# A top-2 expert mixture on one core: router matmuls in column halves, output bank copied by ScalarE and finished by GpSimd

## The chip, the cores and the metric

The program runs on one core of one Trainium2 chip. The metric is the device time of one execution in microseconds; three executions of the kernel before took 2134.59, 2137.79 and 2138.93 us, and their median, 2137.79 us, is the time to beat. The engines are named as the profile names them: PE is TensorE (PEld its weight loads), DVE is VectorE, ACT is ScalarE, POOL is GpSimd, and SP is SyncE, which here only issues DMAs.

## The reference, cut to what matters

The input is an image batch of 4 x 64 channels x 128 x 128. Four residual blocks follow each other: a wavelet mixer, an expert-choice layer, four directional scans of a convolution, and last a mixture of 8 experts of which each token takes 2. The change touches only the last one:

```
t = to_tokens(x)                              # 4 x 16384 tokens of 64 channels
u = layernorm(t)
probs = softmax(u @ router_w + router_b)      # 8 experts
top_p, top_i = top_k(probs, 2); top_p /= sum(top_p)
out[n] = sum over the 2 chosen e of top_p * (u @ expert_w[e] + expert_b[e])
x = x + from_tokens(out)                      # the residual
```

## The kernel before, in words

The first three blocks take some 1655 us and are left alone. The last block is `top2_mixture`. It cuts the image into 64 chunks; a chunk is 128 partitions (64 channels of two neighbouring rows) by 512 tokens. Two chunks, i = 0 and 1, make a step, so there are 32 steps t and some more in which the pipeline fills and empties. One step on each engine works on several steps' data at once:

- POOL adds the scan's output to x in place (`x3`, L1621), two adds a step. It also does the small steps of the router: `weigh` (L1639, L1641), `scale` (L1626, L1628), `split` (L1652 to L1655) and `lower` (L1634).
- PE multiplies each chunk with a matrix that centres it and carries the router's weights (`tiles`, L1504, fp32): x is the stationary operand, 128 columns wide, and 144 columns move. There are four such parts a step, two into `bankA` and two into `bankB`. ACT reads them (`read_tiles`, L1580, L1582) for variance and logits.
- DVE picks the two best experts of each token in eleven small instructions, `choose` 0 to 10 (L1708 to L1740). Of these, 1 (L1711), 3, 4, 6 (L1728) and 8 read two tensors from SBUF; 0, 2, 5 (L1725), 7, 9 and 10 read one. Several of them wait for a POOL instruction, and POOL waits for them in turn.
- PE turns the gates (`turn_gates`, L1513), ACT copies them to SBUF (`copy_gates`, L1598, L1599), and PE spreads them over partitions (`broadcast`, L1525, into one of two banks `pg`).
- DVE multiplies gates and tokens (`z_of`, L1685), eight products Z of 128x1024 a step, each read from `pg` in PSUM and `nd` in SBUF. PE multiplies them with the experts (`experts`, L1539), which add up in the bank `po[i]`. An expert matmul has a stationary operand of 64 columns and writes one half of the 128 output partitions, so two of them, h = 0 and 1, fill both halves.
- DVE adds `po[i]` and x into `yo[i]` (`y_of`, L1692), two a step, and SP stores `yo[i]` (`store_y`, L1473).

Each engine runs its list in the order in which the code writes it, and semaphores join the lists. PE's loop goes over p = 0 to 3: a tile part, two broadcasts (with the two bias matmuls L1532 ahead of each at p = 0 and 2), `turn_gates` at p = 0 and 2, and then two units of experts; so every tile part stands right behind expert matmuls. PE's `broadcast` of unit q waits until Z of unit q - 2 is done, since there are two `pg` banks, and `biases` waits until `y_of` has emptied the bank. The slots of DVE's small work are set by hand:

```
if now(t - 4) and q == 1:
    y_of(t - 4, 1)
if now(t - 1):
    for n in {1: (0,), 3: (1, 2, 3, 4), 5: (5,), 7: (6, 7, 8)}.get(q, ()):
        choose(t - 1, n)
if now(t - 3) and q == 5:
    y_of(t - 3, 0)
```

Of the kernel before, what the change touches and what calls it, by code (L numbers as in the profile page):

```python
# [1387 lines left out]
def top2_mixture(nc, g, a, y_out):  # L1388
# [14 lines left out]
    with ExitStack() as ctx:  # L1403
# [20 lines left out]
        s = {n: m.sem(n) for n in (  # L1424
            "x3", "tiledA", "tiledB", "readA", "readB", "lnv", "rstd", "logits",
            "logits_used", "scaled", "shifted", "lowered", "exp", "chosen", "weighed", "inverse", "gates",
            "turned", "gcopied", "bcast", "z", "zmm", "y")}
        chain, pool_chain, act_chain = (m.sem(n) for n in ("chain", "pchain", "achain"))
        Xv = g.X[:].rearrange("p (s n) -> p s n", s=2)
        x_dst = y_out.rearrange("b c (j t) w -> b t c j w", t=2)  # L1430
# [2 lines left out]
        def xview(t, i):  # L1433

            k, u = divmod(t, 2)
            at = (2 * u + i) * HP * WP + k * (JR * WP)
            return Xv[:, :, at:at + JR * WP]
# [11 lines left out]
        def now(t):  # L1449

            return 0 <= t < PAIRS

        with nc.Block() as block:
            @block.sync
            def _(sp):
                def next_x2(n):
                    wait(sp, s["x3"], n - 3)
                    load_x2(sp, g, n)

                def copy_tokens(t, i):  # L1460
                    n = 2 * t + i
                    wait(sp, s["x3"], n + 1)
                    wait(sp, s["z"], (n - 3) * EP)
                    for h in range(2):
                        for half in range(2):
                            sp.dma_start(nd[t % 2][i][half * C:half * C + C, h, :].rearrange("p (v n) -> p v n", v=2),
                                         xview(t, i)[h * C:h * C + C]).then_inc(nd_in[t % 2][i], 16)

                def store_y(t, i):
                    k, u = divmod(t, 2)  # L1470
                    wait(sp, s["y"], 2 * t + i + 1)
                    for h in range(2):
                        sp.dma_start(x_dst[2 * u + i, h][:, k * JR:k * JR + JR, :],  # L1473
                                     yo[i][h * C:h * C + C].rearrange("p (j w) -> p j w", j=JR)
                                     ).then_inc(y_st[i], 16)

                for t in range(STEPS):
                    if now(t + 2):
                        next_x2(2 * t + 4)
                    if now(t - 4):  # L1480
                        store_y(t - 4, 1)
                    if now(t - 1):
                        copy_tokens(t - 1, 0)
                    if now(t + 2):
                        next_x2(2 * t + 5)
                    if now(t - 3):
                        store_y(t - 3, 0)
                    if now(t - 1):
                        copy_tokens(t - 1, 1)
                for i in range(2):  # L1490
                    sp.wait_ge(y_st[i], 16 * 2 * PAIRS)

            @block.tensor
            def _(pe):
                def tiles(t, i, part):

                    n = 2 * t + i
                    wait(pe, s["x3"], n + 1)
                    bank, t0, done, free = order[part]
                    wait(pe, s[free], n)  # L1500
                    if bank is bankB:
                        wait(pe, s["gcopied"], n - 4)
                    for v in range(2):
                        last = pe.matmul(bank[:, v * TW:v * TW + TW], xview(t, i)[:, t0 // 2, v * P:v * P + P], rx[:],  # L1504
                                         start=True, stop=True)
                    last.then_inc(s[done], 1)

                def turn_gates(t, i, read):
# [19 lines left out]

                def biases(t, i, part):
                    if part == 0:  # L1530
                        wait(pe, s["y"], 2 * t + i - 1)
                    pe.matmul(po[i][:], bias[PLAIN, part], gT[i][PLAIN], start=(part == 0), stop=False,  # L1532
                              skip_group_check=True)

# [28 lines left out]
            @block.scalar  # L1563
            def _(act):
                load_ln_exp(nc, act)

                def read_tiles(t, i):

                    n = 2 * t + i
                    if i == 0:  # L1570
                        wait(act, s["lnv"], t)
                        wait(act, s["logits_used"], t)
                    for bank, t0, done, free in order:
                        wait(act, s[done], n + 1)
                        rows = (i * TILES + t0) * 2
                        tv = bank[:, 0:2 * TW].rearrange("p (t x) -> p t x", t=2)
                        for v in range(2):
                            for h in range(2):
                                r = rows + 2 * v + h
                                act.activation(tv[:, v, h * C:h * C + C], tv[:, v, h * C:h * C + C], ACT.Square,  # L1580
                                               accum_out=V[:, r:r + 1]).then_inc(act_chain, 1)
                        act.activation(L0[:, rows:rows + 4, :].rearrange("p (t h) e -> p t (h e)", h=2),  # L1582
                                       tv[:, :, P:TW], ACT.Copy).then_inc(s["logits"], 1)
                        act.wait_ge(act_chain, (n + 1) * 8 - (0 if t0 else 4))
                        act.wait_ge(s["logits"], 2 * n + (2 if t0 else 1))
                        settle(act, s[free])

                def rstd(t):
                    act.activation(LV[:], V[:], ACT.Ln, bias=g.eps[:, 1:2], scale=1.0 / C).then_inc(s["lnv"], 1)
                    wait(act, s["gates"], t - 1)  # L1590
                    act.wait_ge(s["lnv"], t + 1)
                    act.activation(R[t % 2][:], LV[:], ACT.Exp, scale=-0.5).then_inc(s["rstd"], 1)

                def copy_gates(t, i):
                    n = 2 * t + i
                    wait(act, s["turned"], n + 1)
                    wait(act, s["zmm"], (n - 1) * EP)
                    act.activation(gT[i][0:C], bankB[0:C, :], ACT.Copy)  # L1598
                    act.activation(gT[i][C:C + 2 * G2], bankB[0:2 * G2, :], ACT.Copy).then_inc(s["gcopied"], 1)  # L1599

                for t in range(STEPS):
                    near, ex = t - 2, t - 3
                    if now(ex):
                        copy_gates(ex, 1)
                    if now(t - 1):
                        wait(act, s["shifted"], t)
                        act.activation(EX[:], L[:], ACT.Exp).then_inc(s["exp"], 1)
                    if now(t):
                        read_tiles(t, 0)
                    if now(near):  # L1610
                        copy_gates(near, 0)
                    if now(t):
                        read_tiles(t, 1)
                        rstd(t)

            @block.gpsimd
            def _(pool):
                def x3(t, i):
                    wait(pool, x2_in[t % 2][i], (t // 2) * 16 + 16)
                    xv = xview(t, i).rearrange("p v (j w) -> p v j w", j=JR)  # L1620
                    pool.tensor_tensor(xv, natural(x2[t % 2][i][:]), xv, ALU.add).then_inc(s["x3"], 1)  # L1621

                def scale(t):
                    wait(pool, s["rstd"], t + 1)
# [33 lines left out]
                x3(0, 0)  # L1658
                x3(0, 1)
                for t in range(STEPS):  # L1660
                    if now(t - 2):
                        weigh(t - 2)
                    if now(t - 1):
# [2 lines left out]
                        split(t - 2)  # L1666
                    if now(t - 1):
                        lower(t - 1, 1, "shifted")
                        pool.wait_ge(chain, (t - 1) * LINKS + 5)
                    if now(t + 1):  # L1670
                        x3(t + 1, 0)
# [6 lines left out]
            def _(dve):  # L1678
                def z_of(t, q):
# [3 lines left out]
                    if ep == 0:  # L1683
                        wait(dve, nd_in[t % 2][i], (t // 2 + 1) * ND_SEM)
                    dve.tensor_tensor(Z[q % 4][:], pg[q % 2][:].rearrange("p (h n) -> p h n", h=2), nd[t % 2][i][:],  # L1685
                                      ALU.mult).then_inc(s["z"], 1)

                def y_of(t, i):
                    n = 2 * t + i
                    wait(dve, s["zmm"], (n + 1) * EP)  # L1690
                    wait(dve, y_st[i], t * 32)
                    dve.tensor_tensor(natural(yo[i][:]), po[i][:].rearrange("p (v j w) -> p v j w", v=2, j=JR),  # L1692
                                      xview(t, i).rearrange("p v (j w) -> p v j w", j=JR), ALU.add
                                      ).then_inc(s["y"], 1)

                def choose(t, n):

# [44 lines left out]
                for t in range(STEPS):  # L1742
                    for q in range(UNITS):
                        if now(t - 3):
                            z_of(t - 3, q)
                        if now(t - 2) and q == 0:
                            choose(t - 2, 9)
                            choose(t - 2, 10)
                        if now(t - 4) and q == 1:
                            y_of(t - 4, 1)  # L1750
                        if now(t - 1):
                            for n in {1: (0,), 3: (1, 2, 3, 4), 5: (5,), 7: (6, 7, 8)}.get(q, ()):
                                choose(t - 1, n)
                        if now(t - 3) and q == 5:
                            y_of(t - 3, 0)


class Shared:
# [91 lines left out]
```

## Time and profile before

| what | value |
|---|---|
| three runs, us | 2134.59, 2137.79, 2138.93 (median 2137.79) |
| span of the profiled execution, us | 2135.2 |
| busy share of the span | PE 95%, PEld 72%, DVE 56%, ACT 47%, POOL 24% |
| the mixture | from about 1655 us to the end, some 480 us |

The profile is that of one execution; of it only the span is given, 2135.2 us, which lies 2.6 us below the median of the three runs and between the fastest and the median. A span begins with the first and ends with the last recorded instruction or transfer. The busy shares are averages over four blocks with different limits, so they say little of the last one; the views that follow are therefore taken inside the mixture. Times in a timeline are microseconds from the start of the span. PE's records are matmul passes: an fp32 matmul leaves two records, and a row with x8 holds four matmuls.

### The profile page before, as it was taken

Reading aid. Unit: us, or ns where it says so; the run is one execution under the profiler, and the core shown is the slowest. Engines: PE = TensorE matmul, PEld = TensorE weight load, DVE = VectorE, ACT = ScalarE, POOL = GpSimd, SP = SyncE. Lnnn points to the kernel's source line nnn. Section 1 sums busy time; section 2 is a strip of 40 time slices with the busy share of each in tenths; the row PEclk is TensorE's granted clock in tenths of the full one; section 3 lists DMA queues with packets and bytes.
Section 4 is the critical chain, followed back from the end, with each engine's and each line's share of the span. In section 5 each row is a group of like instructions: output and inputs, shape, how many; then the busy total and the mean of one; then the engine's idle time right before and its main releaser. Section 6 shows DMA issues by size and latency. Waiting matters only on the chain. (4 is left out here: it accounts for less than half of the span.)

```text
span 2135.2 us, 40582 instructions
## 1 busy us (share of the span) xinstructions
PE 2023.2 (95%) x14414; PEld 1528.4 (72%) x14414; DVE 1193.0 (56%) x2548; ACT 1005.2 (47%) x2815; POOL 511.6 (24%) x622
## 2 busy tenths in 40 slices
PE   6999992699999989999999999999999799999998
PEld 3555551377777779999999999999999444444443
DVE  5777778666666653222222222232222599999998
ACT  4666664334444423333344444444444545455452
POOL 4555543222222210000000000000000554555541
PEclk9999996599999999999999999999999799999999
DMA  4955541223223210000000000000000466655653
GB/s 117 242 164 169 163 144 50 68 87 99 90 90 99 86 36 1 0 0 0 0 4 0 0 0 0 20 0 0 0 0 0 114 153 149 153 151 149 153 137 90
DMA packets 192672, 159.04 MB, mean 74 GB/s; under 512 B 25848, under 2 KB 159000, under 8 KB 192536
## 3 DMA queue, kind: packets, MB, share of 16 engines
q1 hardware_dynamic: 190840, 156.89, 26.4%
q8 instruction: 61, 1.00, 0.2%
q0 software_dynamic: 512, 0.53, 0.1%
q14 instruction: 75, 0.61, 0.1%
q10 hardware_dynamic: 1184, 0.00, 0.0%
HBM read 56.70 MB, written 67.11 MB: 58 GB/s over the span
## 5 line engine op out<-in xcount | busy, mean ns | idle before, releaser
L1208 PE MATMUL s_ps<-g_ring,g_T 128*128 128x128 f32 x7620 | 855.7, 274 | 8.5 <-DVE g_ring L1255 8.5
L1208 PEld LDWEIGHTS s_ps<-g_ring,g_T 128*128 128x128 f32 x7620 | 854.6, 192 | 9.2 <-DVE g_ring L1255 9.1
L1244 DVE SCALAR_TENSOR_TENSOR g_ring<-s_ps,s_xs 128x128 f32<-128x128 f32 x508 | 148.7, 293 | 418.3 <-PE s_ps L1208 418.3
L1685 DVE TENSOR_TENSOR tm_Z<-tm_pg,tm_nd 128x1024 f32<-128x1024 f32 x256 | 301.9, 1211 | 22.9 <-PE tm_pg L1525 22.5
L1307 ACT ACTIVATE g_X<-g_ring 128x256 f32<-128x256 f32 x254 | 172.3, 678 | 296.0 <-DVE g_ring L1244 296.0
L1539 PE MATMUL tm_po<-tm_Z,g_wexp 128*64 128x512 f32 x1024 | 249.2, 608 | 0.0
L1291 ACT ACTIVATE g_X<-g_ring 64x256 f32 x256 | 106.9, 418 | 205.5 <-DVE g_ring L1244 203.3
L1244 DVE SCALAR_TENSOR_TENSOR g_ring<-s_ps,g_X 128x128 f32<-128x128 f32 x254 | 74.4, 293 | 210.6 <-PE s_ps L1208 210.6
L1621 POOL TENSOR_TENSOR g_X<-g_x,g_X 128x512 f32<-128x512 f32 x64 | 82.9, 1298 | 349.7 <-POOLq L1184 286.0
L1302 ACT ACTIVATE s_xs<-g_X 128x256 f32<-128x256 f32 x254 | 161.3, 636 | 0.6 <-PEq L1184 0.6
L1539 PEld LDWEIGHTS tm_po<-tm_Z,g_wexp 128*64 128x64 f32 x1024 | 62.5, 137 | 109.9 <-issue 108.1
L1330 POOL MEMSET g_zero<- 128x1 f32 x1 | 0.1, 98 | 578.2 <-POOLq L1184 578.2
L1598 ACT ACTIVATE tm_gT<-tm_bankB 64x512 fp32r<-64x512 f32 x64 | 37.8, 591 | 202.0 <-PE tm_bankB L1513 202.0
L1004 PEld LDWEIGHTS af_ps<-g_yh,g_Tlo 128*128 128x128 f32 x635 | 85.0, 190 | 66.8 <-DVE g_yh L1115 54.3
L533 POOL TENSOR_TENSOR wm_sql<-g_X,wm_sqh 128x512 fp32r<-128x512 f32 x64 | 89.1, 1393 | 132.9 <-DVE wm_sqh L568 131.6
L1004 PE MATMUL af_ps<-g_yh,g_Tlo 128*128 128x256 f32 x635 | 111.5, 306 | 5.9 <-DVE g_yh L1115 4.2
L1115 DVE SCALAR_TENSOR_TENSOR g_yh<-af_ps,g_X 128x256 fp32r<-128x256 f32 x127 | 54.1, 426 | 90.4 <-PE af_ps L1008 87.7
L1008 PE MATMUL af_ps<-g_yl,g_Thi 128*128 128x256 f32 x635 | 99.2, 288 | 0.0
L1004 PE MATMUL af_ps<-g_yh,g_Thi 128*128 128x256 f32 x635 | 98.0, 285 | 0.0
L1525 PE MATMUL tm_pg<-tm_gT,g_sel 32*128 32x512 f32 x512 | 96.2, 449 | 1.2 <-DVE tm_Z L1685 1.1
L1008 PEld LDWEIGHTS af_ps<-g_yl,g_Thi 128*128 128x128 f32 x635 | 86.6, 192 | 0.0
L1004 PEld LDWEIGHTS af_ps<-g_yh,g_Thi 128*128 128x128 f32 x635 | 86.1, 190 | 0.0
(273 smaller groups left out, 2887.7 us busy)
## 6 DMA issues: line engine op xcount, KB each, us to landing
tm_nd<-g_X SPq DMA_DIRECT2D x256, 128.0 KB, 2.4
g_X<-in_x SPq DMA_DIRECT2D x128, 128.0 KB, 2.9
x1s<-g_X SPq DMA_DIRECT2D x64, 256.0 KB, 2.1
x1tok<-g_X SPq DMA_DIRECT2D x64, 256.0 KB, 2.5
g_x<-x2s SPq DMA_DIRECT2D x64, 256.0 KB, 2.9
y<-tm_yo SPq DMA_DIRECT2D x128, 128.0 KB, 2.5
g_X<-x1s SPq DMA_DIRECT2D x32, 256.0 KB, 2.8
x2s<-g_X SPq DMA_DIRECT2D x32, 256.0 KB, 2.0
```

What stands on the lines that cost most here:

```text
L533: pool.tensor_tensor(sq_lo[:], sq[c % 2], sq_hi[:].bitcast(F32), ALU.subtract).then_inc(s["parts"], 1)
L1004: pe.matmul(out, t[:, d * P:d * P + P], g.yh[:, :, d:d + 64], start=(t is g.Tlo and d == 0), stop=False)
L1008: last = pe.matmul(out, g.Thi[:, d * P:d * P + P], g.yl[:, :, d:d + 64], start=False, stop=(d == ND - 1))
L1208: last = pe.matmul(out, g.T[i][:, d * P:d * P + P], g.ring[(u - 1) % RING][:, images(c), d:d + 64], start=(d == 0), stop=(d == ND - 1))
L1244: dve.scalar_tensor_tensor(g.ring[n % RING][:, images(c), inner], conv, 0.0, x[:, images(c)], ALU.max, ALU.add).then_inc(y_ready[c], 1)
L1291: last = act.activation(dst.rearrange("p b j w -> p b (j w)"), src, ACT.Copy)
L1302: act.activation(xs[n % RING][:], line(*place(n)), ACT.Copy).then_inc(staged, 1)
L1307: act.activation(line(*place(n)), g.ring[n % RING][:, :, inner], ACT.Copy).then_inc(stored, 1)
L1525: last = pe.matmul(pg[q % 2][:, h * N:h * N + N], sel[rows, at:at + 2].rearrange("p e c -> p (e c)"), gT[i][rows], start=True, stop=True)
L1539: last = pe.matmul(po[i][h * C:h * C + C, :], wexp[:, ep], Z[q % 4][:, h], start=False, stop=(ep == EP - 1), skip_group_check=True)
L1621: pool.tensor_tensor(xv, natural(x2[t % 2][i][:]), xv, ALU.add).then_inc(s["x3"], 1)
L1685: dve.tensor_tensor(Z[q % 4][:], pg[q % 2][:].rearrange("p (h n) -> p h n", h=2), nd[t % 2][i][:], ALU.mult).then_inc(s["z"], 1)
```

## The change

Three things are done in `top2_mixture`. (1) `tiles` issues each router matmul as two with 64 stationary columns, h = 0 and 1, each writing one half of the bank's partitions. (2) `y_of` leaves DVE. In its place ACT copies the bank `po[i]` to `yo[i]` (`evict`), and POOL adds x to `yo[i]` in place about half a step later (`add_residual`). PE's `biases` waits for the copy and not for the sum. (3) SP's two stores of a step are both for step t - 4 now, chunk 0 first, each in the slot in which the other one stood.

```
                     for v in range(2):
-                        last = pe.matmul(bank[:, v * TW:v * TW + TW], xview(t, i)[:, t0 // 2, v * P:v * P + P], rx[:],
-                                         start=True, stop=True)
+                        for h in range(2):
+                            at = v * P + h * C
+                            last = pe.matmul(bank[h * C:h * C + C, v * TW:v * TW + TW],
+                                             xview(t, i)[:, t0 // 2, at:at + C], rx[:], start=True, stop=True)
                     last.then_inc(s[done], 1)
...
                 def biases(t, i, part):
                     if part == 0:
-                        wait(pe, s["y"], 2 * t + i - 1)
+                        wait(pe, s["evicted"], 2 * t + i - 1)
...
+                def evict(t, i):
+                    wait(act, s["zmm"], (2 * t + i + 1) * EP)
+                    wait(act, y_st[i], t * 32)
+                    act.activation(natural(yo[i][:]), po[i][:].rearrange("p (v j w) -> p v j w", v=2, j=JR), ACT.Copy
+                                   ).then_inc(s["evicted"], 1)
+
                 for t in range(STEPS):
                     near, ex = t - 2, t - 3
+                    if now(t - 4):
+                        evict(t - 4, 1)
                     if now(ex):
                         copy_gates(ex, 1)
...
                     if now(t):
                         read_tiles(t, 0)
+                    if now(ex):
+                        evict(ex, 0)
                     if now(near):
                         copy_gates(near, 0)
...
+                def add_residual(t, i):
+                    wait(pool, s["evicted"], 2 * t + i + 1)
+                    pool.tensor_tensor(natural(yo[i][:]), natural(yo[i][:]),
+                                       xview(t, i).rearrange("p v (j w) -> p v j w", j=JR), ALU.add
+                                       ).then_inc(s["y"], 1)
...
                 for t in range(STEPS):
+                    if now(t - 4):
+                        add_residual(t - 4, 0)
                     if now(t - 2):
                         weigh(t - 2)
...
                     if now(t - 1):
                         lower(t - 1, 1, "shifted")
+                    if now(t - 4):
+                        add_residual(t - 4, 1)
+                    if now(t - 1):
                         pool.wait_ge(chain, (t - 1) * LINKS + 5)
                     if now(t + 1):
                         x3(t + 1, 0)
...
                     if now(t - 4):
-                        store_y(t - 4, 1)
+                        store_y(t - 4, 0)
                     if now(t - 1):
                         copy_tokens(t - 1, 0)
                     if now(t + 2):
                         next_x2(2 * t + 5)
-                    if now(t - 3):
-                        store_y(t - 3, 0)
+                    if now(t - 4):
+                        store_y(t - 4, 1)
```

What the lists of two engines look like in the steady part of the mixture, in words of the built programs (`tm_chain` is the semaphore that DVE's `choose` instructions raise, `tm_chosen` the one of the last of them). POOL before, from the end of `split` to the next `weigh`:

```order
L1655 TENSOR_TENSOR tm_gp<-tm_GG,tm_gp 128x16x16 [waits tm_pchain]
L1634 TENSOR_TENSOR tm_L<-tm_L,tm_m 128x128 [waits tm_chain]
L1621 TENSOR_TENSOR g_X<-g_x_10,g_X 128x2x256 [waits g_x2i10,tm_chain]
L1634 TENSOR_TENSOR tm_L<-tm_L,tm_m 128x128 [waits tm_chain]
L1621 TENSOR_TENSOR g_X<-g_x_11,g_X 128x2x256 [waits g_x2i11]
L1639 TENSOR_TENSOR tm_F<-tm_F 128x128 [waits tm_chosen]
```

The same stretch of POOL in the changed program (line numbers are 12 to 18 higher there):

```order
L1673 TENSOR_TENSOR tm_gp<-tm_GG,tm_gp 128x16x16 [waits tm_pchain]
L1652 TENSOR_TENSOR tm_L<-tm_L,tm_m 128x128 [waits tm_chain]
L1637 TENSOR_TENSOR tm_yo<-tm_yo,g_X 128x2x256 [waits tm_evicted]
L1633 TENSOR_TENSOR g_X<-g_x_10,g_X 128x2x256 [waits g_x2i10,tm_chain]
L1652 TENSOR_TENSOR tm_L<-tm_L,tm_m 128x128 [waits tm_chain]
L1633 TENSOR_TENSOR g_X<-g_x_11,g_X 128x2x256 [waits g_x2i11]
L1637 TENSOR_TENSOR tm_yo<-tm_yo,g_X 128x2x256 [waits tm_evicted]
L1657 TENSOR_TENSOR tm_F<-tm_F 128x128 [waits tm_chosen]
```

The two new adds, L1637, stand in the two places where POOL then waits for `choose`: ahead of the first `x3`, and ahead of `weigh`.

DVE before, from the fourth product of a step to the last `choose`:

```order
L1711 SCALAR_TENSOR_TENSOR tm_A<-tm_L,g_rev 128x128 [waits tm_shifted]
L1714 TENSOR_REDUCE tm_m<-tm_A 128x16 [waits tm_chain]
L1718 TENSOR_TENSOR tm_F<-tm_A,tm_m 128x128 [waits tm_chain,tm_gates]
L1722 SCALAR_TENSOR_TENSOR tm_L<-tm_F,tm_L 128x128 [waits tm_chain,tm_exp]
L1685 TENSOR_TENSOR tm_Z<-tm_pg,tm_nd 128x1024 [waits tm_nd11,tm_zmm,tm_bcast]
L1685 TENSOR_TENSOR tm_Z<-tm_pg,tm_nd 128x1024 [waits tm_zmm,tm_bcast]
L1725 TENSOR_REDUCE tm_m<-tm_L 128x16 [waits tm_chain]
L1692 TENSOR_TENSOR tm_yo<-tm_po,g_X 128x2x256 [waits tm_yst0,tm_zmm]
L1685 TENSOR_TENSOR tm_Z<-tm_pg,tm_nd 128x1024 [waits tm_zmm,tm_bcast] x2
L1728 SCALAR_TENSOR_TENSOR tm_A<-tm_L,g_rev 128x128 [waits tm_lowered]
```

And in the changed program:

```order
L1726 SCALAR_TENSOR_TENSOR tm_A<-tm_L,g_rev 128x128 [waits tm_shifted]
L1729 TENSOR_REDUCE tm_m<-tm_A 128x16 [waits tm_chain]
L1733 TENSOR_TENSOR tm_F<-tm_A,tm_m 128x128 [waits tm_chain,tm_gates]
L1737 SCALAR_TENSOR_TENSOR tm_L<-tm_F,tm_L 128x128 [waits tm_chain,tm_exp]
L1708 TENSOR_TENSOR tm_Z<-tm_pg,tm_nd 128x1024 [waits tm_nd11,tm_zmm,tm_bcast]
L1708 TENSOR_TENSOR tm_Z<-tm_pg,tm_nd 128x1024 [waits tm_zmm,tm_bcast]
L1740 TENSOR_REDUCE tm_m<-tm_L 128x16 [waits tm_chain]
L1708 TENSOR_TENSOR tm_Z<-tm_pg,tm_nd 128x1024 [waits tm_zmm,tm_bcast] x2
L1743 SCALAR_TENSOR_TENSOR tm_A<-tm_L,g_rev 128x128 [waits tm_lowered]
```

Only `y_of` is gone; `choose` and the products keep their order.

## Rows read from the trace of the kernel before

**Rows 1.** The page's 40 slices: busy tenths of PE.

```profile
PE   6999992699999989999999999999999799999998
```

**Rows 2.** Busy time in a stretch: engines, granted clock (PEclk), DMA share, GB/s.

```profile
1840.00:1880.00 40.00, 40.00 (x220) 17.54 (x219) 37.22 (x63) 19.96 (x126) 20.78 (x36) 1.00 0.61 150
```

**Rows 3.** Timeline of DVE over one step: start us, us, instruction, idle before.

```profile
1855.55 1.23 DVE L1685 TENSOR_TENSOR tm_Z<-tm_pg,tm_nd 128x1024 f32<-128x1024 f32 x1 [0.58 <-PE tm_pg L1525]
...
1858.25 0.68 DVE L1692 TENSOR_TENSOR tm_yo<-tm_po,g_X 128x512 f32<-128x512 f32 x1
1858.84 0.28 DVE L1708 TENSOR_REDUCE tm_m<-tm_L 128x16 f32<-128x128 f32 x1
...
1861.30 0.28 DVE L1711 SCALAR_TENSOR_TENSOR tm_A<-tm_L,g_rev 128x128 f32<-128x128 f32 x1
...
1864.87 0.28 DVE L1725 TENSOR_REDUCE tm_m<-tm_L 128x16 f32<-128x128 f32 x1
1865.06 0.68 DVE L1692 TENSOR_TENSOR tm_yo<-tm_po,g_X 128x512 f32<-128x512 f32 x1
1865.76 2.36 DVE L1685 TENSOR_TENSOR tm_Z<-tm_pg,tm_nd 128x1024 f32<-128x1024 f32 x2
1868.03 0.28 DVE L1728 SCALAR_TENSOR_TENSOR tm_A<-tm_L,g_rev 128x128 f32<-128x128 f32 x1
...
1869.52 1.23 DVE L1685 TENSOR_TENSOR tm_Z<-tm_pg,tm_nd 128x1024 f32<-128x1024 f32 x1 [0.56 <-PE tm_pg L1525]
```

**Rows 4.** Timeline of POOL over the same step.

```profile
1860.18 0.41 POOL L1634 TENSOR_TENSOR tm_L<-tm_L,tm_m 128x128 f32<-128x128 f32 x1
1862.77 1.30 POOL L1621 TENSOR_TENSOR g_X<-g_x,g_X 128x512 f32<-128x512 f32 x1 [2.18 <-DVE tm_L L1722]
...
1865.59 1.30 POOL L1621 TENSOR_TENSOR g_X<-g_x,g_X 128x512 f32<-128x512 f32 x1
1869.04 0.45 POOL L1639 TENSOR_TENSOR tm_F<-tm_F 128x128 f32<-128x128 f32 x1 [2.15 <-DVE tm_F L1734]
```

**Rows 5.** Timeline of PE: experts, the tile part behind them, the bias matmul.

```profile
1855.67 1.94 PE L1539 MATMUL tm_po<-tm_Z,g_wexp 128*64 128x512 f32 x8
1857.53 0.76 PE L1504 MATMUL tm_bankA<-g_rx,g_X 128*128 128x144 f32 x4
1858.22 0.49 PE L1532 MATMUL tm_po<-tm_gT,g_bias 32*128 32x512 f32 x1
```

**Rows 6.** Timeline of the weight loads over the same stretch.

```profile
1855.66 0.20 PEld L1539 LDWEIGHTS tm_po<-tm_Z,g_wexp 128*64 128x64 f32 x4 [0.37 <-issue]
1856.15 0.14 PEld L1539 LDWEIGHTS tm_po<-tm_Z,g_wexp 128*64 128x64 f32 x2 [0.29 <-issue]
1856.58 0.14 PEld L1539 LDWEIGHTS tm_po<-tm_Z,g_wexp 128*64 128x64 f32 x2 [0.28 <-issue]
...
1857.53 0.54 PEld L1504 LDWEIGHTS tm_bankA<-g_rx,g_X 128*128 128x128 f32 x4 [0.81 <-issue]
```

**Rows 7.** Weight loads and matmuls in the wavelet block, half-width L432 behind half-width L425.

```profile
200.16 0.36 PEld L432 LDWEIGHTS wm_lg<-g_X 128*64 128x64 f32 x4
...
200.39 1.02 PE L432 MATMUL wm_lg<-g_X 128*64 128x512 f32 x4
```

**Rows 8.** Timeline early in the mixture, POOL and DVE; then L1728: durations ns min/median/max.

```profile
1671.93 1.29 POOL L1621 TENSOR_TENSOR g_X<-g_x,g_X 128x512 f32<-128x512 f32 x1
...
1672.01 1.36 DVE L1728 SCALAR_TENSOR_TENSOR tm_A<-tm_L,g_rev 128x128 f32<-128x128 f32 x1 [1.45 <-POOL tm_L L1634]
...
L1728 DVE SCALAR_TENSOR_TENSOR tm_A<-tm_L,g_rev x32: 278/282/1362, 1672.0 to 2105.6; 128x128 f32<-128x128 f32 x32
```

**Rows 9.** Durations by source line, ns min/median/max.

```profile
L1621 POOL TENSOR_TENSOR g_X<-g_x,g_X x64: 1288/1298/1306, 1659.6 to 2075.3; 128x512 f32<-128x512 f32 x64
...
L485 ACT ACTIVATE g_X<-wm_xc x64: 597/597/600, 17.9 to 313.9; 128x512 f32<-128x512 f32 x64
...
L1655 POOL TENSOR_TENSOR tm_gp<-tm_GG,tm_gp x32: 729/736/740, 1677.6 to 2110.0; 128x256 fp32r<-128x256 f32 x32
```

More of the change, by code:

```diff
@@ L1426, in top2_mixture @@
             "logits_used", "scaled", "shifted", "lowered", "exp", "chosen", "weighed", "inverse", "gates",
-            "turned", "gcopied", "bcast", "z", "zmm", "y")}
+            "turned", "gcopied", "bcast", "z", "zmm", "evicted", "y")}
         chain, pool_chain, act_chain = (m.sem(n) for n in ("chain", "pchain", "achain"))
@@ L1686, in z_of @@
                                       ALU.mult).then_inc(s["z"], 1)
[L1688 to L1694, printed above, removed]
                 def choose(t, n):
@@ L1748, in _ @@
                             choose(t - 2, 10)
-                        if now(t - 4) and q == 1:
-                            y_of(t - 4, 1)
                         if now(t - 1):
@@ L1753, in _ @@
                                 choose(t - 1, n)
-                        if now(t - 3) and q == 5:
-                            y_of(t - 3, 0)
 class Shared:
```

## The prediction, written before the changed kernel ran

> **What bounds the kernel now.** The change lies in the mixture, so I began with the page's 40 slices: PE is busy in nine tenths of nearly every slice [rows 1], the mixture being slices 32 to 40. That is an average with other blocks ahead of it, so the next view was the busy time in a stretch of 40 us of the mixture's steady part [rows 2]: PE 40.00 us of 40.00, DVE 37.22, ACT 19.96, POOL 20.78, at a granted clock of 1.00 (the upper level, 2.4 GHz). PE is the bound there, DVE stands 7% behind it, and ACT and POOL have half their time free. Then the timeline of DVE over one step: from one first product at 1855.55 to the next at 1869.52 a step is **13.97 us**, and DVE idles once in it, 0.56 us ahead of the first product, for PE's broadcast [rows 3]. An instruction of DVE starts some 0.08 us before the one in front of it is over (the pair at 1865.76 takes 2.36 us, two single ones 1.23 each), so with no wait the product could have come 0.64 us sooner: DVE needs 13.33 us a step. The reader is to see that PE can be made faster by at most 0.64 us a step before DVE sets the pace, and that whatever makes DVE later then counts in full.
>
> **PE: column halves.** What a tile part costs is read between the experts ahead of it and the bias behind it. The weight loads show four expert matmuls (x8) as four pairs of passes, both halves together: the first pair takes 0.49 us (1855.66 to 1856.15), the others 0.43 (1856.15 to 1856.58) [rows 6], so they end at 1855.66 + 0.49 + 3 x 0.43 = 1857.44. The tile starts at 1857.53, 0.09 later, and the bias at 1858.22, 0.69 after it [rows 5]. A pass of 144 columns at the same rate is 0.43 x 144/512 = 0.12 us, four are 0.48. What is left of 0.69 + 0.09 is 0.30: a turn-round of 0.09 on either side and 0.12 for the first weights, which nothing covers (their load, at 1857.53, starts with the matmul, after 0.81 us without one [rows 6]). Half-width matmuls that follow half-width matmuls pay neither: in the wavelet block L432's weights load at 200.16, 0.23 us ahead of its first matmul at 200.39 and under L425's passes [rows 7]. The changed tile has the same 64 columns as the experts in front of it, and its eight passes should run as four pairs of 0.12 as the experts' do. I take 0.09 + 0.12 = **0.20 us saved per part, 0.80 per step**: PE would need 13.17. Bounds: if the turn-round in front stays, only the first load shrinks, to what half-width weights cost the experts (0.49 - 0.43 = 0.06), and 0.06 is saved per part; if the two halves do not overlap at all, eight passes of 0.12 make the part 0.28 us longer with the other savings kept. I take the upper value, as rows 7 are the nearest case: two different half-width lines in a row.
>
> The Trainium skill, page TensorEngine Tiling (Array Packing), section Performance Considerations, offers column tiling for a stationary operand of at most 64 columns; these have 128, so by that page there is nothing to pack and the sum for PE would be zero, the kernel then ending where the last rival's arithmetic puts it.
>
> **DVE: `y_of` goes.** From start to start it holds DVE 0.59 us (1858.25 to 1858.84) and 0.70 us (1865.06 to 1865.76) [rows 3]: 13.33 - 1.29 = 12.04.
>
> **POOL: two adds come.** The nearest row is `x3`, 1.30 us for an add of the same size and with one interleaved operand [rows 9]. POOL has room: it waits 2.18 us ahead of the first `x3` and 2.15 ahead of `weigh` [rows 4], and these are the two places where the adds go. But what it waits for there are DVE's `choose` 1 to 4 and 6 to 8. So an add runs just when these do, and early in the mixture the trace shows what that costs. POOL's add of 1671.93 to 1673.22 had begun 0.08 us before `choose` 6 (L1728); this took 1.36 us, not 0.28, and ended at 1673.37, 0.15 after the add [rows 8]. Of its 32 instances the median is 0.282 and the greatest 1.362. L1728 and L1711 read two tensors from SBUF; a product Z reads one there, and beside it POOL's adds keep their 1.30 [rows 4, 9]. In steady state POOL never adds while they run, since it waits for them. In the changed list it does, twice a step:
>
> - `choose` 1 (L1711): the add starts when `lower` ends, 1860.18 + 0.41, less the 0.04 by which POOL's follow each other, so it runs from 1860.55 to 1861.85. L1711, at 1861.30 before, is due 0.59 earlier without `y_of`, at 1860.71: inside the add. It would end at 1862.00 and not 1860.99: +1.01.
> - `choose` 6 (L1728), counted from `choose` 5 (1864.87): the second `x3` starts 0.72 after it and the add behind that runs from 1866.85 to 1868.15. L1728 was due at +3.16, now at +2.46, or 1867.33: again inside. It would end at 1868.30 and not 1867.61: +0.69.
>
> DVE then needs 12.04 + 1.01 + 0.69 = **13.74 us a step**, more than PE's 13.17. So I expect DVE to take the lead, PE to wait (its broadcasts stand behind products that are done later), and a step to fall by 13.97 - 13.74 = 0.23 us, not by 0.80. Bounds of an add: no less than `x3`; above, the rate of the slowest two-tensor row of this size class, L1655, 0.736 us for 256 elements and so 1.47 for 512 [rows 9]. I take 1.30, as only the interleaved output differs from `x3`. Each tenth of a microsecond more puts 0.1 on both blocks.
>
> The Trainium skill, page SBUF — State Buffer, section "SBUF: two separate sides", has the same lock: whichever of a GpSimd instruction and a VectorE one with two SBUF inputs starts first holds their common port for the whole instruction. Taken at its word a blocked L1711 or L1728 would begin after the add and end 0.28 behind it, 0.13 later twice a step; by that page a step is an estimated 14.00 us, and the whole about 2139. Rows 8 show 0.15, and the measurement decides.
>
> **What lies beside.** ACT's copy: 0.60 us from PSUM to SBUF at this size [rows 9]; two a step on an engine half idle [rows 2], each in front of a `copy_gates` that waits for PE anyway. Without that cover they would be 1.2 us a step, still not the longest list. PE's bias now waits for the copy of two chunks ago, which is over a whole half step earlier. SP: a store waits for an add, and a token copy behind it waits for the store. The adds end at 1861.85 and 1868.15, the copies are released by the fourth and eighth product, which end at the start of L1711 and of L1728; so a store is ready before the copy behind it could go, and the token buffers are filled two steps ahead. Nothing for either.
>
> **Sum.** 32 steps have experts, 28 of them tiles, products and adds together: 28 x 0.23 = 6.4. The first with experts has no add yet and saves about the 0.6 that DVE allows. At the end ACT's copy, POOL's add and the hand-over (0.60 + 1.30 + 0.1) stand where `y_of` took 0.68: +1.3. In all -6.4 - 0.6 + 1.3 = **-5.7 us**: a span of 2135.2 - 5.7 = 2129.5, and for the median, which is 2.6 above that span, 2137.8 - 5.7 = **2132.1 us**.
>
> **Rivals.**
> - The adds miss `choose`, or the port doesn't bind here. DVE needs 12.04, PE 13.17; but between the first broadcast and the fourth PE still waits for two products with two small instructions between, so I leave 0.1 of the 0.8: 28 x 0.7 = 19.6, with the ends 19, **2119**. For it: ACT and POOL may drift. Against: POOL's list puts the adds exactly there.
> - *Slower*: the interleaved output makes POOL's add longer. The gain is gone at 1.30 + 0.23/2 = 1.42 us. At L1655's rate, 1.47, a step is 13.74 + 0.34 = 14.08: 28 x 0.11 - 0.6 + 1.5 = +4.0, **2141.8**. For it: L1655 writes every other block, and is slower per element than `x3`. Against: it also converts its output, and `x3` reads interleaved at no visible price.
> - The halves save 0.06 or nothing per part, because the turn-round is due to something other than the width. PE at 13.97 - 0.24 = 13.73, level with DVE: **2133**. With nothing saved, 13.97 stays and the end costs 1.3: **2139.1**.
> - The halves run one after the other: 4 x 0.28 a step more, 28 x 1.1 = 31: **2170**. The experts' pairs speak against it.
>
> **Chances.** Forecast 0.50; no block 0.12; longer add 0.15; halves of little use 0.18; halves in series 0.05. About 0.2% (4.3 us) is what a measurement of this kernel tells from no change. Faster by more than that: most of the forecast (0.42), no block (0.12) and a part of the third (0.05), 0.59; within it 0.25; slower 0.16. The range goes from the second case, 2119, to the longer add, 2142; 0.05 to 0.1 lies beyond.
>
> **What would show it.** Right: tile to bias near 0.5 to 0.6 us, with the tile's weights loaded under the experts; L1711's and L1728's successors (L1726, L1743) near 1.0 us and not 0.28, ending 0.15 behind an add; add near 1.30; PE waiting for Z; a step of 13.7. Wrong: those at 0.28 (no block), an add over 1.42, or a tile part as long as before.

## The result, and the profile after

The changed kernel took **2133.09 us**, the median of 11 runs (2128.79 to 2135.95), against 2137.79 us for the kernel before, also of 11 (2133.58 to 2138.93). The ratio is 0.9982, its 95% interval 0.9973 to 0.9990: a gain of 4.7 us by the medians, 0.18% by the ratio, close to the bound that the prediction set between faster and no change. The forecast was 2132.1.

The profiled execution has a span of 2133.4 us, 1.7 less than the one before. Most of the difference between the two gains lies in code that the change does not touch: the first `x3` of the mixture starts at 1662.7 us here and at 1659.6 before, and over the profiles of this case it starts anywhere from 1656.5 to 1662.7. So profiles are compared below from the first `x3` to the end of the last instruction. This stretch took 475.57 us before and takes 470.69 now: **4.88 less**.

The busy times of the stretch that [rows 2] showed, and the products by source line (who waited for them), first of the kernel after:

```profile
1840.00:1880.00 40.00, 39.76 (x270) 18.33 (x266) 38.70 (x57) 24.36 (x134) 27.62 (x41) 1.00 0.60 152
```

```profile
L1708 DVE TENSOR_TENSOR tm_Z<-tm_pg,tm_nd x256: 1160/1216/1225, 1688.7 to 2125.0; 128x1024 f32<-128x1024 f32 x128
its engine sat idle before it (us, times) until:
  PE tm_pg L1527: 9.1, 12
...
who waited for it (us, times):
  PEld tm_po L1541: 18.4, 63
  PEld tm_pg L1527: 14.4, 34
```

And the same view of the kernel before:

```profile
  PE tm_pg L1525: 22.5, 35
who waited for it (us, times):
  PEld tm_pg L1525: 3.2, 4
  PEld tm_po L1539: 1.8, 4
```

The lead has changed hands. Before, DVE sat idle 22.5 us for PE's broadcasts; now it does so for 9.1, and PE's weight loads wait 32.8 us for products (before: 5.0). Not all of that is lost to PE, since a load can wait under the passes ahead of it; what PE loses is read from its starts further down. DVE works 38.70 us of 40, although `y_of` is gone from it. The reader should look for what fills it, in its timeline over one step, from product pair to product pair:

```profile
1852.09 2.35 DVE L1708 TENSOR_TENSOR tm_Z<-tm_pg,tm_nd 128x1024 f32<-128x1024 f32 x2
1854.35 0.96 DVE L1743 SCALAR_TENSOR_TENSOR tm_A<-tm_L,g_rev 128x128 f32<-128x128 f32 x1
...
1858.64 0.27 DVE L1723 TENSOR_REDUCE tm_m<-tm_L 128x16 f32<-128x128 f32 x1
1858.94 2.36 DVE L1708 TENSOR_TENSOR tm_Z<-tm_pg,tm_nd 128x1024 f32<-128x1024 f32 x2
1861.21 1.17 DVE L1726 SCALAR_TENSOR_TENSOR tm_A<-tm_L,g_rev 128x128 f32<-128x128 f32 x1
...
1865.67 0.28 DVE L1740 TENSOR_REDUCE tm_m<-tm_L 128x16 f32<-128x128 f32 x1
1865.87 2.35 DVE L1708 TENSOR_TENSOR tm_Z<-tm_pg,tm_nd 128x1024 f32<-128x1024 f32 x2
1868.13 0.97 DVE L1743 SCALAR_TENSOR_TENSOR tm_A<-tm_L,g_rev 128x128 f32<-128x128 f32 x1
```

POOL's adds in the same step:

```profile
1860.92 1.31 POOL L1637 TENSOR_TENSOR tm_yo<-tm_yo,g_X 128x512 f32<-128x512 f32 x1
...
1867.65 1.31 POOL L1637 TENSOR_TENSOR tm_yo<-tm_yo,g_X 128x512 f32<-128x512 f32 x1
```

A step is 13.78 us (1852.09 to 1865.87). `choose` 1 (L1726) and `choose` 6 (L1743) took 0.28 each before [rows 3]; now they take 1.17 and 0.97. The adds end at 1862.23 and 1868.96, the two operations at 1862.38 and 1869.10: 0.15 and 0.14 behind, as at L1728 in [rows 8]. That this is so in nearly every step is what the durations by source line say (ns, min/median/max), with those of the add and of ACT's copy; of the 32 instances of either operation, 29 take over 0.9 us:

```profile
L1726 DVE SCALAR_TENSOR_TENSOR tm_A<-tm_L,g_rev x32: 281/1165/1314, 1672.0 to 2095.3; 128x128 f32<-128x128 f32 x32
...
L1743 DVE SCALAR_TENSOR_TENSOR tm_A<-tm_L,g_rev x32: 282/968/1362, 1675.1 to 2102.4; 128x128 f32<-128x128 f32 x32
...
L1637 POOL TENSOR_TENSOR tm_yo<-tm_yo,g_X x64: 1287/1298/1310, 1701.8 to 2128.5; 128x512 f32<-128x512 f32 x64
...
L1606 ACT ACTIVATE tm_yo<-tm_po x64: 620/643/652, 1699.6 to 2127.8; 128x512 f32<-128x512 f32 x64
```

PE's side, the part that answers to [rows 5], with the turn behind it, and the next half step:

```profile
1856.04 1.94 PE L1541 MATMUL tm_po<-tm_Z,g_wexp 128*64 128x512 f32 x8
1857.80 0.66 PE L1506 MATMUL tm_bankA<-g_rx,g_X 128*64 128x144 f32 x8
1858.39 0.49 PE L1534 MATMUL tm_po<-tm_gT,g_bias 32*128 32x512 f32 x1
1858.40 0.49 PE L1527 MATMUL tm_pg<-tm_gT,g_sel 32*128 32x512 f32 x2
...
1859.21 0.62 PE L1515 MATMUL tm_bankB<-g_unit,tm_gp 128*64 128x128 f32 x4
...
1865.13 0.50 PE L1534 MATMUL tm_po<-tm_gT,g_bias 32*128 32x512 f32 x1
...
1866.24 0.63 PE L1515 MATMUL tm_bankB<-g_unit,tm_gp 128*64 128x128 f32 x4
```

From experts to tile it is 1.76 us (1.86 before), from tile to bias 0.59 (0.69 before). The weight loads show part of it: the first pair for the tile now starts under the last pair of expert passes. Why the 0.10 us ahead of the tile goes, no row shows.

```profile
1857.38 0.14 PEld L1506 LDWEIGHTS tm_bankA<-g_rx,g_X 128*64 128x64 f32 x2 [0.28 <-issue]
```

So a part costs PE 0.19 to 0.20 us less. What PE does with it is seen behind the bias: from there to the turn it was 0.66 us in both half steps before, as these rows of the kernel before say,

```profile
1858.88 0.63 PE L1513 MATMUL tm_bankB<-g_unit,tm_gp 128*64 128x128 f32 x4
...
1865.21 0.49 PE L1532 MATMUL tm_po<-tm_gT,g_bias 32*128 32x512 f32 x1
...
1865.87 0.63 PE L1513 MATMUL tm_bankB<-g_unit,tm_gp 128*64 128x128 f32 x4
```

and it is 0.82 and 1.11 now: 0.16 + 0.45 = 0.61 us a step in which a broadcast waits for a product, as the greater of the two waits shows in the weight loads:

```profile
1865.81 0.18 PEld L1527 LDWEIGHTS tm_pg<-tm_gT,g_sel 32*128 32x128 f32 x2 [0.39 <-DVE tm_Z L1708]
```

13.78 less 0.61 is 13.17, the need of PE that the prediction named. The page counts this as busy time; only starts against starts show it.

### The profile page after: what moved, and what is told of

It reads as the page before. It is cut to its first block and busy times, and to the rows that moved or that the text cites. A ratio compares the mean times of both kernels' runs of the same rounds, so it can differ in the third digit from the quotient of the medians.

```text
span 2133.4 us, 41670 instructions
## 1 busy us (share of the span) xinstructions
PE 2018.1 (95%) x14926; PEld 1536.1 (72%) x14926; DVE 1198.2 (56%) x2484; ACT 1047.3 (49%) x2879; POOL 592.6 (28%) x686
## 5 line engine op out<-in xcount | busy, mean ns | idle before, releaser
L1527 PE MATMUL tm_pg<-tm_gT,g_sel 32*128 32x512 f32 x512 | 107.6, 470 | 1.4 <-DVE tm_Z L1708 0.9
L1637 POOL TENSOR_TENSOR tm_yo<-tm_yo,g_X 128x512 f32<-128x512 f32 x64 | 83.1, 1298 | 15.7 <-ACT tm_yo L1606 15.7
```

The costliest lines, as they stand in the source:

```text
L1527: last = pe.matmul(pg[q % 2][:, h * N:h * N + N], sel[rows, at:at + 2].rearrange("p e c -> p (e c)"), gT[i][rows], start=True, stop=True)
L1637: pool.tensor_tensor(natural(yo[i][:]), natural(yo[i][:]), xview(t, i).rearrange("p v (j w) -> p v j w", j=JR), ALU.add).then_inc(s["y"], 1)
```

## The experiments

A kernel's median, its number of runs and the ratio to the kernel before (with interval) stand first; the ratio is to runs of the kernel before made beside that run, whose medians were 2137.79 us (the change), 2137.57 (`halves_only`, `offload_only`, `moved_add`, `one_input`) and 2137.01 (the others). It is not the quotient of the medians and differs from it by up to 0.1%. The mixture is the stretch named above, read from each profile; the step is the mean of 28.

| run | median us | ratio | mixture us | step us |
|---|---|---|---|---|
| kernel before | 2137.79 (11) | 1 | 475.57 | 13.98 |
| the change | 2133.09 (11) | 0.9982 [0.9973, 0.9990] | 470.69 | 13.79 |
| halves_only | 2118.05 (6) | 0.9917 [0.9903, 0.9931] | 457.44 | 13.35 |
| offload_only | 2137.35 (12) | 1.0007 [0.9997, 1.0016] | 477.50 | 14.00 |
| moved_add | 2116.11 (5) | 0.9904 [0.9890, 0.9917] | 456.43 | 13.32 |
| one_input | 2130.62 (8) | 0.9971 [0.9958, 0.9985] | 468.72 | 13.72 |
| reduce_copy | 2116.77 (5) | 0.9906 [0.9892, 0.9920] | 456.31 | 13.30 |
| halves_grouped | 2121.93 (4) | 0.9925 [0.9910, 0.9941] | 461.12 | 13.47 |
| split_add | 2120.58 (5) | 0.9919 [0.9905, 0.9933] | 458.77 | 13.38 |
| moved_dve_end | 2116.87 (5) | 0.9908 [0.9894, 0.9922] | 455.58 | 13.32 |

**The change in two parts.** `halves_only` is the kernel before with this edit alone:

```
-                        last = pe.matmul(bank[:, v * TW:v * TW + TW], xview(t, i)[:, t0 // 2, v * P:v * P + P], rx[:],
-                                         start=True, stop=True)
+                        for h in range(2):
+                            at = v * P + h * C
+                            last = pe.matmul(bank[h * C:h * C + C, v * TW:v * TW + TW],
+                                             xview(t, i)[:, t0 // 2, at:at + C], rx[:], start=True, stop=True)
```

> The kernel before with one part of the change alone: the router matmuls as column halves; y_of stays on DVE. My theory (a part costs PE 0.19 us less, DVE needs 13.33 us a step with y_of, and nothing on POOL holds it up): a step of 13.4 us instead of 13.99, so 28 x 0.59 = 16.5 less, and 0.6 for the first step: 2137.8 - 17 = about 2121 us, so some 12 us faster than the whole change. Rival one, the halves are worth only what the whole change gained, since PE had other waits to fill: 2133. Rival two, without the relief of DVE the halves give nothing, because DVE at 93% was already as good as full: 2138, a step of 13.97.

The step fell to 13.35 and the time to 2118.05. The halves alone are worth four times what the whole change gained, with `y_of` still in DVE's list. PE waits little for products there: from bias to turn it is 0.71 and 0.79 us in the two half steps of one step, against 0.66 before, so PE's own need is again 13.35 - 0.18 = 13.17. The second of them:

```profile
1862.07 0.50 PE L1534 MATMUL tm_po<-tm_gT,g_bias 32*128 32x512 f32 x1
...
1862.86 0.63 PE L1515 MATMUL tm_bankB<-g_unit,tm_gp 128*64 128x128 f32 x4
```

`offload_only` is the changed kernel with that edit undone:

> The changed kernel with the router matmuls at full width again; ACT's copy, POOL's adds and the order of the stores stay. My theory: DVE then needs 13.74 us, PE 13.97, so the step stays 13.97 to 13.99 although choose 1 and choose 6 are held up (0.9 to 1.2 us each, hidden behind PE), and the end costs 1.3 to 1.7: 2139 us. Rival one, y_of's going is what gained the 4.7 us: 2133. Rival two, the two blocks and PE's own time add up instead of hiding: a step of 14.2 or more, 2145.

2137.35 us, a ratio that holds 1; the mixture is 1.93 longer, 1.65 of it at the end. The operations are held up here too, medians 0.94 and 0.67 us, and PE's full-width parts hide it:

```profile
L1724 DVE SCALAR_TENSOR_TENSOR tm_A<-tm_L,g_rev x32: 280/944/1282, 1667.0 to 2097.1; 128x128 f32<-128x128 f32 x32
...
L1741 DVE SCALAR_TENSOR_TENSOR tm_A<-tm_L,g_rev x32: 281/666/1362, 1670.1 to 2104.1; 128x128 f32<-128x128 f32 x32
```

So in the mixture: halves -18.1, offload +1.9, both -4.9. The parts do not add up: the offload takes back 13.3 of what the halves give.

**Is it the place of the adds?** `moved_add` changes where one line stands in POOL's list:

```
-                    if now(t - 4):
-                        add_residual(t - 4, 1)
                     if now(t - 1):
                         pool.wait_ge(chain, (t - 1) * LINKS + 5)
                     if now(t + 1):
                         x3(t + 1, 0)
+                    if now(t - 4):
+                        add_residual(t - 4, 1)
```

> The changed kernel with one line moved: POOL's add for chunk 1 stands behind the first x3 of the step, beside products that read PSUM, and no longer ahead of it, beside choose 1. Nothing is taken out and nothing added. My theory (port held by the add): choose 1 (L1726 in the changed kernel) falls from 1.17 us to 0.28, DVE needs some 12.9 us a step, PE's 13.17 and a short wait of its broadcasts set it: 13.35 to 13.4 instead of 13.77, so 28 x 0.40 = 11 less than the whole change: about 2122 us. choose 6 may stay near 0.97. Rival one, POOL's extra 2.6 us of work slow DVE wherever they stand: 2133, a step of 13.77. Rival two, the wait goes to the second lower, which now comes behind two long adds, and so to choose 6: a step between 13.5 and 13.8, 2126 to 2133.

2116.11 us. The same work on the same engines, 17 us less, of which 14.3 in the mixture. `choose` 1 is back at 0.28, and `choose` 6 fell too, as DVE now comes to it when the other add is nearly over:

```profile
L1726 DVE SCALAR_TENSOR_TENSOR tm_A<-tm_L,g_rev x32: 281/281/293, 1668.5 to 2078.7; 128x128 f32<-128x128 f32 x32
...
L1743 DVE SCALAR_TENSOR_TENSOR tm_A<-tm_L,g_rev x32: 283/395/1364, 1671.6 to 2084.7; 128x128 f32<-128x128 f32 x32
```

Where it stands now, POOL's extra work costs DVE only the 0.11 us that `choose` 6 still waits. DVE waits for PE again, twice a step:

```profile
1856.86 2.36 DVE L1708 TENSOR_TENSOR tm_Z<-tm_pg,tm_nd 128x1024 f32<-128x1024 f32 x2 [0.48 <-PE tm_pg L1527]
...
1860.44 1.23 DVE L1708 TENSOR_TENSOR tm_Z<-tm_pg,tm_nd 128x1024 f32<-128x1024 f32 x1 [0.27 <-PE tm_pg L1527]
```

Even so the offload is worth little: the mixture takes 456.43 us here and 457.44 with the halves alone, 1.0 less, and the ranges of the runs overlap (2115.42 to 2117.86 and 2116.65 to 2121.59). Once the parts were cheaper PE waited only 0.18 us a step for DVE, so there was little left for a relief of DVE to gain.

**Is it the two inputs?** Two kernels leave the adds where the change put them and alter only what `choose` 1 and 6 are (`choose` 1 is shown; `choose` 6 is changed alike). The first:

```
-    linked(dve.scalar_tensor_tensor(A_[:], L[:], 0.0, revb, ALU.is_equal, ALU.mult), 2)
+    linked(dve.tensor_scalar(A_[:], L[:], 0.0, None, ALU.is_equal), 2)
```

> The changed kernel with choose 1 and choose 6 as operations with one tensor input: they mark where the logits are zero and leave out the product with the small table that only decides between equal logits. The adds stay where the change put them. My theory (an add of POOL and an operation with two SBUF inputs exclude each other): both take 0.3 us or less under the same adds, and the step falls to 13.35 to 13.5: about 2122 us. Rival one, anything of DVE that runs under an add is held up, whatever its inputs: both stay near 1 us, 2133. Rival two, the hold-up passes to the next operation with two inputs (choose 3 or choose 8), which comes 0.6 us later and under the same add: half of the gain, about 2127.

A miss: 2130.62, and both still near 1 us.

```profile
L1725 DVE TENSOR_SCALAR tm_A<-tm_L x32: 218/1098/1246, 1671.8 to 2093.3; 128x128 f32<-128x128 f32 x32
...
L1742 DVE TENSOR_SCALAR tm_A<-tm_L x32: 217/903/1298, 1674.9 to 2100.3; 128x128 f32<-128x128 f32 x32
```

Taken alone this speaks for rival one, that anything is held up. But the least durations, 0.217 and 0.218, stand below the 0.28 of the operation replaced: with one input it runs at a higher rate, so two things had changed. The second kernel takes an operation with one input at the ordinary rate, a reduction over an axis of length one:

```
+    linked(dve.tensor_reduce(A_[:], L[:].unsqueeze(3), AXX, ALU.max), 2)
```

> The changed kernel with choose 1 and choose 6 as a reduction over an axis of length one, which copies the logits: one SBUF input, and at the ordinary rate of 0.28 us (the operation of the run before with one input took 0.22 us alone, so it ran in a faster mode). The table that decides between equal logits is left out, as there; the adds stay where the change put them. Theory one (an add excludes operations with two SBUF inputs and those in the fast mode, but not an ordinary one with one input, as the reductions of choose 5 and 9, which keep 0.28 beside POOL): both stay at 0.28 us under the adds, choose 3 may lose some 0.2 to the end of an add, DVE needs about 12.3, and the step is 13.35: 2121 us (2118 from the halves alone, 1.7 at the end, a little for choose 3). Theory two (everything but a product is held up by an add): both near 1 us, 13.7 a step, 2131 to 2133.

2116.77, a step of 13.30. `choose` 1 begins 0.28 us after an add and is over long before it:

```profile
1863.91 1.29 POOL L1637 TENSOR_TENSOR tm_yo<-tm_yo,g_X 128x512 f32<-128x512 f32 x1
...
1864.19 0.28 DVE L1725 TENSOR_REDUCE tm_A<-tm_L 128x128 f32<-128x128 f32 x1
```

Under the same adds both take 0.28 throughout, and the next operation with two inputs, `choose` 3, meets the end of an add:

```profile
L1725 DVE TENSOR_REDUCE tm_A<-tm_L x32: 274/277/286, 1667.1 to 2076.9; 128x128 f32<-128x128 f32 x32
...
L1742 DVE TENSOR_REDUCE tm_A<-tm_L x32: 274/275/286, 1670.2 to 2083.2; 128x128 f32<-128x128 f32 x32
...
L1732 DVE TENSOR_TENSOR tm_F<-tm_A,tm_m x32: 291/468/612, 1667.7 to 2077.6; 128x128 f32<-128x128 f32 x32
```

**Is it held per instruction?** `split_add` issues each add as two, each of half the tokens (SP's wait for the sum counts twice as far):

```
-                    pool.tensor_tensor(natural(yo[i][:]), natural(yo[i][:]),
-                                       xview(t, i).rearrange("p v (j w) -> p v j w", j=JR), ALU.add
-                                       ).then_inc(s["y"], 1)
+                    for v in range(2):
+                        part = natural(yo[i][:])[:, v]
+                        pool.tensor_tensor(part, part, xview(t, i).rearrange("p v (j w) -> p v j w", j=JR)[:, v],
+                                           ALU.add).then_inc(s["y"], 1)
```

> The changed kernel with each residual add as two instructions of half the size (some 0.66 us each), same place, same work. Theory one (the port is held per instruction): choose 1 and choose 6 wait for the end of one half only, so they take 0.3 to 0.8 us and not 1.17 and 0.97, choose 3 may meet the second half and lose 0.1 to 0.4; together 0.6 to 0.9 less for DVE, 12.9 to 13.2, and a step of 13.35 to 13.45: about 2121 us. Theory two (POOL's next instruction takes the port before DVE can, as its instructions follow without a gap): choose 1 and choose 6 as long as before, 13.8 a step, 2133.

2120.58, a step of 13.38: theory one. `choose` 1 gets through between the two halves:

```profile
L1727 DVE SCALAR_TENSOR_TENSOR tm_A<-tm_L,g_rev x32: 283/610/743, 1671.8 to 2083.7; 128x128 f32<-128x128 f32 x32
...
L1744 DVE SCALAR_TENSOR_TENSOR tm_A<-tm_L,g_rev x32: 281/688/1362, 1674.9 to 2090.2; 128x128 f32<-128x128 f32 x32
...
L1639 POOL TENSOR_TENSOR tm_yo<-tm_yo,g_X x128: 731/742/800, 1701.6 to 2117.0; 128x256 f32<-128x256 f32 x128
```

**Does the order of the halves matter?** `halves_grouped` is `halves_only` with the two loops exchanged (h outside, v inside):

> The run with the halves alone, with the order inside a part changed: both matmuls of half 0, then both of half 1, in place of halves in turn. Theory one (two matmuls overlap because they use different column halves, and only neighbours in the list do): only the middle pair overlaps, so a part has some seven times 0.12 us instead of four, 0.37 more; PE then needs 13.17 + 1.5 = 14.65 a step and the time is about 2118 + 28 x 1.3 = 2154 us. Theory two (the two records that overlap belong to one matmul, or PE looks further ahead than one matmul): no change, 2118.

A miss: 2121.93, not 2154. The part, from its start to the next broadcast, is 0.64 us (0.59 with the halves in turn):

```profile
1856.60 0.71 PE L1506 MATMUL tm_bankB<-g_rx,g_X 128*64 128x144 f32 x8
1857.24 0.73 PE L1527 MATMUL tm_pg<-tm_gT,g_sel 32*128 32x512 f32 x4
```

```profile
1856.24 0.13 PEld L1506 LDWEIGHTS tm_bankB<-g_rx,g_X 128*64 128x64 f32 x1 [0.35 <-issue]
1856.61 0.44 PEld L1506 LDWEIGHTS tm_bankB<-g_rx,g_X 128*64 128x64 f32 x7 [0.23 <-issue]
```

The eight half-width passes still take far less than the 0.96 us expected. One cover is lost: ahead of the part only one of the two first loads is done (x1 at 1856.24, x2 with the halves in turn). Theory two, no change, is the nearer one. Which of the passes overlap, and whether the two of a pair belong to one matmul or to two, these rows do not say.

**A version that takes both.** `moved_dve_end` is `moved_add` with the two sums of the last step done by DVE, as before the change:

> The run with the moved add, and in the last of the 32 steps the two sums go back to DVE, which has no other work by then; nothing else is changed. Expected: the 1.6 us that ACT's copy and POOL's add cost at the end come back, the step stays 13.31: 2116.1 - 1.6 = 2114.5 us. Rival: the end is set by the last store and not by the sum, 2116.

Not settled by the medians: 2116.87 against 2116.11, ranges 2114.00 to 2118.25 and 2115.42 to 2117.86. In the traces the time from the last product to the end fell by 1.56 us (8.41 to 6.85), but the mixture as a whole by 0.85 only: its first step, where the two programs do the same, came out 0.42 longer, and the last products 0.32 later. Either beats both kernels of this case; `moved_add` has the smaller edit.

## Why the prediction was right, point by point

- **The time** was 1.0 us off, and the direction right. Of 0.2% as the bound of what can be told, the medians (0.22%) lie just beyond, the ratio (0.18%) just inside. The mechanism is the one forecast; that the number came so close is in part luck, as the points on the step and on the ends show.
- **PE, 0.20 per part**: 0.10 ahead of the part and 0.10 in it, by starts. Shown also by `halves_only`. "The halves of little use" and "in series" are out.
- **The lock**: the one instance in the timeline of [rows 8] carried the forecast (one other of the 32 was as long), and it carried rightly. Forecast 1.29 us for `choose` 1 and 0.97 for `choose` 6; measured medians 1.165 and 0.968. The first is shorter because DVE came to it 0.29 us after the add began, not 0.16; the end, 0.15 behind the add, is as forecast. `moved_add`, `reduce_copy` and `split_add` show that it is the add, its place and its length that cost this.
- **The step that was mis-sized** is the sum's "28 x 0.23 = 6.4": the 28 steps took 391.51 us before and 386.03 now, 5.48 less or 0.20 a step. Most steps are 13.77; four between 13.54 and 14.05 make the mean 13.79. Two errors nearly cancel in it. In the step shown the two operations hold DVE from their start to the next one's for 1.20 us (to 1862.41) and 1.00 (to 1869.13), against 0.31 and 0.32 before, so the blocks added 0.89 and 0.68, and not 1.01 and 0.69. With 12.04 that makes 13.61. The other 0.17 of the 13.78 has no term in the sum; some 0.10 of it is a short wait of DVE for PE, by starts. The pair of products behind `choose` 0 starts at 1858.94, 0.03 after that operation ends and 0.05 after PE's broadcast of 1858.40 does, where without a wait it starts 0.08 before the operation in front of it ends. So the two engines wait for each other in turn, and a step is a little longer than what either needs.
- **DVE idles twice in [rows 3], not once**: the second `y_of` ends at 1865.74 and the product behind it starts at 1865.76, not 0.08 before, so 0.10 of its 0.70 us was a wait. DVE needed 13.23 us, and PE could gain 0.74 before DVE set the pace, not 0.64. The 12.04 without `y_of` holds, since the 0.10 stood in both terms; in `halves_only` the second `y_of` takes 0.60 from start to start.
- **The ends**: the first step with experts 0.65 shorter (forecast 0.6); what lies behind the last step's first product 1.33 longer (forecast 1.3): 1.66 more after the last product, 0.33 less ahead of it. The forecast sized only what comes after the last product, at 1.3; the 0.33 that the last step saves without `y_of` had no term, and makes up for it. With the 0.09 by which the mixture's start is shorter, 0.65 + 5.48 + 0.09 - 1.33 = 4.89.
- **No block** was a rival at 2119, and `reduce_copy`, which comes near that case (`choose` 3 still waits), took 2116.77. The 0.1 left to PE's wait was about right: 13.30 to 13.32 against 13.17.
- **The longer add** fell: 1.298, equal to `x3`. Its upper bound had been set too high. `split_add`'s half of 256 elements took 0.742 us where the whole takes 1.298, so 0.742 - (1.298 - 0.742) = 0.19 us of each instruction does not grow with its size, an estimate that takes the rest as proportional to it; doubling L1655's 0.736 [rows 9] counted that twice.

The Trainium skill, page SBUF — State Buffer, section "SBUF: two separate sides", names two classes of VectorE operation that exclude a GpSimd one: those with two SBUF inputs, and those in a mode that uses both ports. The traces agree with the first: L1726 takes 1.165 us. They bear out the second as far as the operation with one input goes, 0.217 alone and 0.903 and 1.098 in the median under an add; that it ran in such a mode is inferred from its 0.217, no row names the mode. Where the page lets the blocked one begin only after the other, it ends 0.15 us behind here, not its own 0.28, and the one with one input 0.08 to 0.09 behind, not its own 0.22.

## What to carry to other kernels

When work goes to POOL to relieve DVE, read from the two timelines what DVE does in the very place where POOL is idle: a slot that is free because POOL waits for DVE's small SBUF operations is the one in which a long POOL instruction holds them up. Put it beside operations that read PSUM, or cut it in two. And run the parts of a change alone: here one part gained 19 us and the other gave most of it back, which the sum hid. Moved to a better place the other part does no such harm, but is worth some 1 us of the mixture at most: with the halves alone PE hardly waited for DVE.

## What the runs showed that was not expected

- The comparison with a single input (TENSOR_SCALAR, 128x128, SBUF to SBUF) took 0.217 us alone, against 0.28 with two, and an add held it up all the same.
- With both matmuls of one half ahead of both of the other, a part still took 0.64 us, not the 0.96 expected.
- The unchanged blocks ahead of the mixture ended anywhere within 6.2 us from one profile to the next, more than the change gained.
